# One add and one clip for each group of edges in a two-layer graph network

### What does this kernel compute?

```
h = x
for _ in range(2):
    edge_input = concatenate([h[src], h[dst], edge_attr])      # 103125 x 288
    m_ij = relu(edge_input @ We1 + be1) @ We2 + be2
    h = h + segment_sum(m_ij, dst, num_segments=3125)
h = h + bias
x = layernorm(x + h)
...    # graph convolution, relu, residual, layernorm
```

### What was edited?

VectorE waits for both halves of the gathered rows and for both banks, and adds all gathered chunks of a group in one instruction, which reads across the two banks. ScalarE waits for that add, clips the chunks that were not gathered out of PSUM, and then clips all gathered chunks in one instruction. Each of the two counts its semaphore up by 2 at the end; the waits of the other engines are as before.

```diff
-                            act.wait_ge(pre_added, 2 * n + 1)
-                            m = msg[s][:, 0:HALF, 0:P]
-                            nc.scalar.activation(m, m, ACT.Relu).then_inc(relu_done, 1)
                             act.wait_ge(pre_added, 2 * n + 2)
                             if added < CH:
                                 nc.scalar.activation(msg[s][:, added:CH, 0:P],
                                                      ps_pre(s, 1)[:, (added % HALF) * P:].rearrange(
                                                          "p (c f) -> p c f", f=P), ACT.Relu)
-                            m = msg[s][:, HALF:added, 0:P]
-                            nc.scalar.activation(m, m, ACT.Relu).then_inc(relu_done, 1)
+                            m = msg[s][:, 0:added, 0:P]
+                            nc.scalar.activation(m, m, ACT.Relu).then_inc(relu_done, 2)
...
                         for h in range(2):
                             dve.wait_ge(rows_in[s][h], rows_of(p, s, h, i, r))
-                            dve.wait_ge(pre_mm, 2 * n + h + 1)
-                            c0, c1 = h * HALF, min((h + 1) * HALF, gathered(g, r))
-                            V.tensor_tensor(msg[s][:, c0:c1, 0:P],
-                                            ps_pre(s, h)[:, 0:(c1 - c0) * P].rearrange("p (c f) -> p c f", f=P),
-                                            gat[s][:, c0:c1, :], ALU.add).then_inc(pre_added, 1)
+                        dve.wait_ge(pre_mm, 2 * n + 2)
+                        c1 = gathered(g, r)
+                        V.tensor_tensor(msg[s][:, 0:c1, 0:P],
+                                        ps[:, 2 * s:2 * s + 2, :].rearrange("p h (c f) -> p (h c) f", f=P)[:, 0:c1, :],
+                                        gat[s][:, 0:c1, :], ALU.add).then_inc(pre_added, 2)
```

### Where does the old version spend its time?

One profiled execution on the slowest core, in us unless ns is written; L12 is line 12 of the kernel. 1 busy time (PEld: TensorE's weight loads), 2 busy tenths in 40 slices (PEclk: granted clock), 3 DMA queues, 4 the chain that ended last, 5 costly groups with the idle time before them and its releaser, 6 DMA issues.

```text
span 2329.7 us, 55205 instructions
## 1 busy us (share of the span) xinstructions
PE 2030.8 (87%) x15614; PEld 1746.8 (75%) x15614; DVE 1652.4 (71%) x4033; ACT 1509.9 (65%) x2564; POOL 1618.8 (69%) x1702
## 2 busy tenths in 40 slices
PE   2799999999999998899999899999898599989985
PEld 2677777777777776777777777777777488888884
DVE  2877777777777774677677777777774767677675
ACT  0688787787777784587887878887886422222223
POOL 3577777777777775577777777777777366677662
PEclk8899999999999999899999999999999799999998
DMA  5333333333333333433333333333333111111111
GB/s 136 91 105 104 105 103 102 104 104 104 104 104 104 104 104 92 122 102 105 104 104 104 105 104 104 104 104 105 104 105 92 54 49 51 47 50 49 47 48 45
DMA packets 153926, 214.16 MB, mean 92 GB/s; under 512 B 72836, under 2 KB 106490, under 8 KB 153711
## 3 DMA queue, kind: packets, MB, share of 16 engines
q0 software_dynamic: 54032, 110.68, 17.6%
q1 hardware_dynamic: 92638, 98.41, 15.0%
q10 hardware_dynamic: 7168, 4.09, 0.8%
HBM read 202.89 MB, written 10.12 MB: 91 GB/s over the span
## 4 chain that ended last, share of the span: by engine, by line
POOL 38%; PE 25%; issue 23%; DVE 5%; ACT 3%; DMA 3%; POOLq 1%; DVEq 1%; SPq 0%; ACTq 0%
POOL gat L568 38%; PE ps L789 7%; PE ps L798 7%; PE ps L716 5%; DVE shot L1380 2%; PE ps L637 2%; PE ps L630 1%; PE ps L643 1%; DMA gat<-dst_row 1%; DMA gat<-p_dram,idx 1%; ACT away L998 1%; DMA cbase_dram<-cint 0%; DVE msg L1400 0%; PE ps L690 0%; ACT msg L1028 0%
## 5 line engine op out<-in xcount | busy, mean ns | idle before, releaser
L568 POOL DMA_INDIRECT gat<-p_dram,idx x1352 | 1290.5, 954 | 452.9 <-issue 410.2
L1380 DVE TENSOR_SCALAR shot<-ps,row_id 128x512 fp32r<-128x512 f16 x1254 | 851.0, 743 | 207.2 <-PE ps L716 123.6
L716 PE MATMUL ps<-shot,p_hi 128*128 128x512 f32 x1650 | 681.7, 413 | 3.0 <-issue 1.8
L716 PE MATMUL ps<-shot,p_lo 128*128 128x512 f32 x1650 | 661.6, 401 | 0.0
L568 POOL DMA_INDIRECT gat<-z_dram,idx x328 | 314.3, 958 | 167.8 <-issue 107.6
L630 PEld LDWEIGHTS ps<-rhs,lhs 96*128 96x128 f32 x3232 | 404.4, 193 | 35.0 <-ACT lhs L974 18.6
L630 PE MATMUL ps<-rhs,lhs 96*128 96x128 f32 x3232 | 413.2, 278 | 17.5 <-ACT lhs L974 17.5
L716 PEld LDWEIGHTS ps<-shot,p_hi 128*128 128x128 f32 x1650 | 320.9, 195 | 94.9 <-issue 30.5
L716 PEld LDWEIGHTS ps<-shot,p_lo 128*128 128x128 f32 x1650 | 320.9, 194 | 63.9
L998 ACT ACTIVATE away<-ids_row,row_neg 128x512 f32<-128x512 f16 x396 | 284.1, 717 | 21.7 <-PE ps L716 3.4
L1400 DVE TENSOR_TENSOR msg<-ps,gat 128x512 f32<-128x512 f32 (+2 forms) x404 | 229.7, 596 | 78.6 <-DMA gat<-p_dram,idx 43.9
(11 more groups left out here) (167 smaller groups left out, 2258.2 us busy)
## 6 DMA issues: line engine op xcount, KB each, us to landing
dbc<-dst_row SPq DMA_DIRECT2D x202, 256.0 KB
lhs<-eaT SPq DMA_DIRECT2D x202, 128.0 KB
gat<-p_dram,idx POOLq DMA_INDIRECT x1352
rhs<-q_dram SPq DMA_DIRECT2D x202, 32.0 KB
gat<-z_dram,idx POOLq DMA_INDIRECT x328
idx<-src_g SPq DMA_DIRECT2D x243, 4.0 KB
p_dram<-node_a ACTq DMA_DIRECT2D x12, 256.0 KB
q_dram<-node_b SPq DMA_DIRECT2D x12, 256.0 KB, 3.3
```

The lines of the kernel that those rows point to most:

```text
L568: return pool.indirect_dma_start(out=out_, out_offset=None, in_=table, in_offset=bass.IndirectOffsetOnAxis(ap=index, axis=0))
L716: mm = nc.tensor.matmul(ps_own, table[:, t, :], shot_tile(k, t), start=(t == 0 and table is p_hi), stop=(t == HI - 1 and table is p_lo))
L1380: last = V.tensor_scalar(shot_tile(k, t), ps_ids, row_id[:, t:t + 1], None, ALU.is_equal)
```

### How fast was the old version?

| | |
|---|---|
| time, median of 3 | 2332.76 us (2329.33 to 2332.82) |
| profiled execution | 2331.31 us, span 2329.7 us |
| PE busy | 2030.8 us (87%) |
| VectorE busy | 1652.4 us (71%) |
| ScalarE busy | 1509.9 us (65%) |
| GpSimd busy | 1618.8 us (69%) |
| chain that ended last | POOL 38%, PE 25%, issue 23%, DVE 5%, ACT 3%, DMA 3% |

### Faster or slower?

Run time went up by 1.2%.

The kernel takes 2359.61 us (median of 4 runs, 2356.05 to 2361.64) against 2332.5 us for the kernel before: ratio 1.0118, with a 95% interval of 1.0100 to 1.0135. It is slower by 27.1 us.

The account below looks back on a forecast made before the run. GpSimd's gathers were taken to bound both passes. A delay of 0.43 us over 89 groups, 38 us, less 15.2 us of slack gave 23 us per pass; half of both, 22 us, made 2355 us, range 2330 to 2382.

Parts of the forecast that it names:

- add, clip and sums lose their overlap: Message passes: the change saves one fixed cost per engine but ends this overlap; kernel slower, 22 us altogether, chance 0.67.
- the gathers set the pace: Both message passes: GpSimd's 592 gathers of 0.945 us plus 179.8 us of gaps fill the 739 us window.
- the loop of the other engines: TensorE, VectorE and ScalarE in the passes: only just faster than the gathers, 15.2 us in all, 0.17 us per group.
- the sums end 0.6 us later: Group at 1000 us: the sixteen matmuls would end near 1003.45 instead of 1002.83, 0.6 us later.
- a group in which ScalarE comes late: Groups in the message passes: the loss is about half the matmuls, 0.35 us.
- The total: Both passes: 23 us in the second, the first alike, half of both counted: 22 us slower, 2355 us.
- The rival: Both passes: gathers run up to a buffer ahead, delay absorbed, about 2327 us; chances 0.06 faster, 0.27 within 0.2%.
- Late release of the gather buffer: Experiments' explanation, no chance given: joined add frees the buffer's first half 0.5 us later, so GpSimd's gathers start late.

### Why the prediction came out, and which step of it failed

The main cause of the loss is the joined clip: it ends the overlap in which ScalarE clipped the first four chunks while VectorE added the rest, and TensorE summed them while ScalarE clipped the rest. With the clip joined alone the kernel took 2364.38 us against 2331.87; with the add joined alone 2336.06. It is the order that costs, not the long instruction: with the add joined, the clip left in two and the sums held back to both clips, the kernel took 2373.6 us against 2330.4.

Most of the loss comes through TensorE's clock. With three spare multiplies in TensorE's longest wait the changed kernel keeps the upper clock and takes 2337.86 us against 2330.4, so 0.39% is left of 1.18%, two thirds gone; in the first pass, 16.1 of the 18.1 us. The sums still end nearly as late behind the add as without them: 1.88 against 1.91 us with seven gathered chunks, 3.58 with six in both.

- That the kernel gets slower because add, clip and sums lose their overlap held, by the times just given.
- That the gathers set the pace held for the kernel before: from 150 to 900 us GpSimd was never idle for more than 0.3 us ahead of a gather. It failed for the first pass of the changed kernel. A gather takes as long (a median of 944 ns, 945 before), but GpSimd's idle time there grew by 18.3 us over 0.305 us per gather, 10.8 of them in waits for VectorE's add.
- That the loop of the other engines has some 15 us of slack in a pass was right in kind: VectorE's waits for gathered rows, 15.2 us from 150 to 900 us, are gone in the changed kernel. No run measures the slack itself.
- That the sums end 0.6 us later in a group where ScalarE waits for the add held for groups that nothing else holds up: from the start of the add to the end of the sums the shortest took 2.39 us before and 2.92 after. The parts were also near: the add 1.08 us, the clip of seven chunks 0.94 against an estimate of 0.99.
- That a group in which ScalarE comes late loses 0.35 us was too much. In such a group of six gathered chunks, from ScalarE's first instruction on the messages to the end of the sums, it took 1.67 us before (315.70 to 317.37) and 1.80 us after (508.80 to 510.60). The one clip gives back most of what TensorE loses.
- The total came out near by luck. The prediction took 0.43 us for each of 89 groups, less 15.2 us of slack, as 23 us in the second pass, about as much in the first, and halved both. The delay was near: from the end of the add to the end of the sums, the mean group took 0.39 us longer in the first pass and 0.35 in the second. By the prediction's sum that is 16 to 20 us in each pass before the halving (estimate). Measured are 3.0 us in the second, 18.1 in the first, and 1.9 in the first with three spare multiplies, at nearly the same delay. So the step from the delay to the loss failed, and what was missing in it is what TensorE's wait does to its clock.
- In the first pass the wait before the sums of the six-chunk group grew from 1.13 to 1.61 us. After it the matmuls could run 0.43 us apart for 3.5 us, then 0.23 us. The wider spacing is the lower of the two levels, 1.2 against 2.4 GHz. The slices of 20 us with a fallen clock went from 5 to 16 of 40. At 1.7 us lost in each fall, 11 more make about 19 us (estimate), near the 18.1 us by which the pass grew. This is no rule: with nothing changed but the sums held back to both clips, 7 more falls in the first pass cost 0.3 us. As far as these runs show, a fall costs where the delay has left no slack.
- The Trainium skill says in "TensorE: Matmul & The Clock Gate", section "What's actually happening", that a gate passes all or half of the clock's pulses by how busy TensorE has been of late. The trace agrees on the two levels: nearly a factor of two, 0.43 to 0.23 us.
- The rival, that the delay is absorbed, holds for most of the second pass, which grew by 3.0 us only. TensorE's waits for the clips rose by 15.3 us there (58.8 to 74.1 us from 1040 to 1780 us), about the 15.2 us of VectorE's waits that went. But that sum doesn't tell the passes apart: in the first they rose by 16.8 us, against 15.2 too.

Late release of the gather buffer, the other suspect, is excluded as the main cause: with the joined add alone the release is as late, and the kernel slower by 0.16%; with the clip joined alone it is as early as before, and the kernel slower by 1.43%. Lost overlap and clock act in turn: the order makes the waits longer, the clock falls after some of them, and only where both together exceed the slack does the pass grow. With the sums held back to both clips, and nothing else changed, 12 fallen slices in the first pass cost nothing (865.4 against 865.1 us), 28 in the second cost 11 us (871.1 against 860.1 us).

The spare multiplies also remove the falls that the kernel before has, 5 and 12 slices in the two passes, and the kernel before was not run with them. They could win little there: from 150 to 900 and from 1040 to 1780 us it shows no idle time ahead of a gather longer than 0.3 us, so its falls cost the gathers nothing.

Why the falls multiplied in the first pass and not in the second stays open. The length of the wait alone doesn't decide: in the first pass a fall followed TensorE's longest regular wait, ahead of the sums of the six-chunk group, in 4 of 30 cases at 1.13 us before and in 15 of 32 at 1.61 us after, while in the second pass the wait grew from 1.50 to 1.99 us and falls followed in 12 of 31 cases before and 11 of 31 after. The first pass has extra sums of the edge weights on TensorE and VectorE.

### What carries over to other kernels?

Two half-size instructions in a chain of engines are not only two fixed costs: the second half hides behind the next engine's work on the first. Before joining them, look which engine waits at the end of the chain and how much slack it has there; here about 0.1 us of busy time was saved per group on VectorE and as much on ScalarE (18.3 and 22.4 us over 202 groups), on engines that were 71 and 65% busy, and TensorE's wait grew instead. Where TensorE waits in a loop near its limit, compare the spacing of the matmuls behind the wait, as the clock can cost more than the wait itself: here the wait grew by 0.5 us, and a fall behind it cost 1.7.

### What did the runs show that was not expected?

- Spare work sped the kernel up: about 1.4 us of multiplies whose result is overwritten, in every third group, took the changed kernel from 1.18% to 0.39% over the one before. With two more of them per group, which outlasted the clip by 0.73 us, it stood at 0.86%.
- Costs did not add: the add joined (0.16%) and the sums behind both clips (0.55%) made 1.93% together, as would follow if the slack can be spent only once.
- A multiply of 128 by 256 fp32 columns ran as two matrix instructions, about 0.47 us together, twice what was reckoned.
